# Two banks for the down products of a feed-forward, and a later place for one block of values in an attention

**Profile.** The page is one execution under the profiler, slowest core; times in us unless marked ns, Lnnn a source line. Parts: engine busy times, 40 slices in busy tenths (PEclk is TensorE's granted clock), DMA queues, the critical chain, the costliest instruction groups (busy, mean ns, idle before and its releaser), DMA issues.

```text
span 1105.1 us, 16075 instructions
## 1 busy us (share of the span) xinstructions
PE 1039.6 (94%) x6100; PEld 419.5 (38%) x6100; DVE 740.2 (67%) x1196; ACT 683.6 (62%) x1144; POOL 169.8 (15%) x119
## 2 busy tenths in 40 slices
PE   9799999988999999999999999999999979999998
PEld 5233333335433333333333334443334323334443
DVE  2688327346999999999999721034899997971110
ACT  4787525346088888888888774357676855724331
POOL 0222631006000001000000000000333341440000
PEclk9999999999999999999999999999999999999999
DMA  8000000038870321303000000000000000000000
GB/s 274 1 1 1 0 1 0 0 125 239 264 135 3 66 43 26 64 4 65 8 4 7 9 1 1 0 1 0 1 0 1 1 0 1 1 10 1 9 10 9
DMA packets 30243, 38.37 MB, mean 35 GB/s; under 512 B 7004, under 2 KB 21340, under 8 KB 29784
## 3 DMA queue, kind: packets, MB, share of 16 engines
q1 hardware_dynamic: 30168, 37.36, 13.1%
HBM read 23.23 MB, written 13.86 MB: 34 GB/s over the span
## 4 chain that ended last, share of the span: by engine, by line
PE 60%; DVE 13%; ACT 7%; issue 2%; DVEq 0%; ACTq 0%
PE PS L1536 17%; PE PS L1059 10%; PE PS L1035 6%; DVE ffn L947 6%; ACT arena L1069 3%; PE PS L1521 2%; PE PS L1524 2%; PE PS L937 2%; PE PS L1547 2%; DVE PS L1084 2%; PE PS L1603 2%; PE PS L1101 1%; ACT arena L1075 1%; PE PS L1713 1%; PE PS L1002 1%
## 5 line engine op out<-in xcount | busy, mean ns | idle before, releaser
L1069 ACT ACTIVATE arena<-PS 128x384 f32<-128x384 f32 (+1 forms) x512 | 257.9, 547 | 81.5 <-PE PS L1035 68.9
L947 DVE CUSTOM_DVE_ANT_0 ffn<-PS,XP 128x1024 bf16<-128x1024 f32 x256 | 301.3, 1217 | 6.7 <-PE PS L937 5.0
L937 PE MATMUL PS<-arena 48*128 48x512 bf16 (+3 forms) x704 | 172.3, 323 | 5.6 <-DVE MX L947 5.5
L1035 PE MATMUL PS<-arena 50*128 50x512 bf16 (+3 forms) x640 | 169.2, 317 | 1.7 <-ACT arena L1069 1.7
L1059 PE MATMUL PS<-arena 128*32 128x256 f32 x2048 | 162.1, 392 | 1.4 <-ACT arena L1080 0.5
L1566 ACT ACTIVATE arena<-PS,w_scl 128x512 f32<-128x512 f32 x64 | 43.6, 687 | 125.8 <-PE PS L1536 125.6
L1536 PE MATMUL PS<-arena,w_h1T 128*128 128x512 f32 x256 | 115.4, 594 | 0.3 <-DVE arena L1575 0.3
L1536 PE MATMUL PS<-arena,w_h2T 128*128 128x512 f32 x256 | 115.0, 594 | 0.0
L1035 PEld LDWEIGHTS PS<-arena 50*128 50x128 bf16 x640 | 49.4, 93 | 101.6 <-ACT arena L1069 65.9
L1750 DVE TENSOR_TENSOR_SCAN arena<-arena 128x512 f32<-128x512 f32 x64 | 81.6, 1275 | 2.7 <-ACT arena L1734 2.5
L1536 PEld LDWEIGHTS PS<-arena,w_h1T 128*128 128x128 f32 x256 | 48.3, 190 | 59.4 <-issue 54.0
(11 more groups left out here) (233 smaller groups left out, 1575.7 us busy)
## 6 DMA issues: line engine op xcount, KB each, us to landing
arena<-scr SPq DMA_DIRECT2D x64, 192.0 KB, 5.4
scr<-arena SPq DMA_DIRECT2D x16, 384.0 KB, 4.6
scr<-arena SPq DMA_DIRECT2D x16, 256.0 KB, 4.2
scr<-arena SPq DMA_DIRECT2D x16, 128.0 KB, 3.0
XP<-xT SPq DMA_DIRECT2D x1, 1024.0 KB, 4.9
w_h1T<-h1T SPq DMA_DIRECT2D x1, 1024.0 KB, 7.2
w_h2T<-h2T SPq DMA_DIRECT2D x1, 1024.0 KB, 8.4
out_xT<-XR SPq DMA_DIRECT2D x4, 256.0 KB, 2.2
```

The source lines that it names most:

```text
L937: mm = t.matmul(PS[:, bank, k0 - lo:k1 - lo], packed(m, g, v, slice(q * P, (q + 1) * P), KP), packed(m, g, 2 + v, slice(k0, k1), KP), star ...
L947: v.tensor_tensor_reduce(JUNK[:, u % 2, :], PS[:, bank:bank + 2, :].rearrange("p a b -> p (a b)"), STRIP[:, at:at + S], 1.0, -3.0e38, ALU. ...
L1035: mm = t.matmul(PS[:, score_bank(T, i), at:at + b_ - a_], packed(n, g, 2 + v, slice(kt * P, (kt + 1) * P), KP + MROWS), packed(n, g, v, sl ...
L1069: nc.scalar.activation(PT[:, T % 2, score_head(T, i), a0_:a1_], PS[:, score_bank(T, i), a0_:a1_], ACT.Exp).then_inc(s_free, 1)
```

**Old kernel.**

| what | value |
|---|---|
| median of three runs | 1106.72 us |
| the profiled execution's own time | 1106.86 us |
| its span in the trace | 1105.1 us |
| TensorE (PE) busy | 1039.6 us, 94% |
| VectorE (DVE) busy | 740.2 us, 67% |
| ScalarE (ACT) busy | 683.6 us, 62% |
| granted TensorE clock, mean of the span | 0.995 |
| granted TensorE clock, 43 to 46 us | 1.00 |
| granted TensorE clock, 49 to 51 us | 0.50 |
| feed-forward's down products, both uses | lines 590, first at 138.2 us, last at 229.3 us |

**Task.**

```python
# first attention, 16 heads of 8, a dilated window
q, k, v = split(x @ qkv_w.T + qkv_b)
q = q / (norm(q) + EPS); k = k / (norm(k) + EPS)
attn = softmax(where(allowed, q @ k.T, -inf))
out = (attn @ v) @ out_w.T + out_b
# feed-forward (int weights, scaled by 1/127), hidden width 384
h = silu(x @ wg.T) * (x @ wu.T)
out = h @ wd.T
# order of the first layer: x += attention; x += feed-forward; x += gated scan; x += feed-forward
```

**Change tried.** In the feed-forward, the down products of the first chunk of a round go to bank 5 and those of the second to bank 4, VectorE reads them there, and the wait of the second asks only for what the first one asked. In the first attention the fifth block of values of the next chunk is issued behind the denominator and value products instead of ahead of them, and in chunk 0, at window 4, three matmuls of 256 columns that nobody reads are put where it stood, into bank 6.

```diff
                     if c > 0 and w == 4:
                         a0_project_pe(t, c - 1, (2, 3))
-                    if c + 1 < NCH and w == 4:
-                        a0_v_pe(t, c + 1, 1)
+                    if c == 0 and w == 4:
+                        unread_pe(t, 3, 6)
                 if n > 0:
                     a0_values_pe(t, n - 1)
+                if c + 1 < NCH and w == 4:
+                    a0_v_pe(t, c + 1, 1)
...
                 stage = (1, 3)[use]
-                t.wait_ge(x_ready, 1 + NCH * stage + c)
+                t.wait_ge(x_ready, 1 + NCH * stage + (c - j))
                 for b in range(NJ0):
-                    mm = t.matmul(PS[:, 4, :], ffn0[:, 2 * HID0 + b * P:2 * HID0 + (b + 1) * P], F0_H[:, j, b, :],
+                    mm = t.matmul(PS[:, 5 - j, :], ffn0[:, 2 * HID0 + b * P:2 * HID0 + (b + 1) * P], F0_H[:, j, b, :],
                                   start=(b == 0), stop=(b == NJ0 - 1))
...
-                    v.tensor_tensor(dst, PS[:, 4, :], XP[:, chunk(c)], ALU.add).then_inc(x_ready, 1)
+                    v.tensor_tensor(dst, PS[:, 5 - j, :], XP[:, chunk(c)], ALU.add).then_inc(x_ready, 1)
                 else:
-                    v.tensor_tensor(XR[:, chunk(c)], PS[:, 4, :], XR[:, chunk(c)], ALU.add).then_inc(x_ready, 1)
+                    v.tensor_tensor(XR[:, chunk(c)], PS[:, 5 - j, :], XR[:, chunk(c)], ALU.add).then_inc(x_ready, 1)
```

**Forecast.** TensorE was taken to bound the kernel in both places; 4.8 us (feed-forward) plus 1.6 us (first attention) made 6.4 us off 1106.72 us, forecasting 1100.3 us, with a range of 1098.6 to 1102.8 us.

**Outcome.** Run time went down by 0.65%.

The changed kernel takes 1100.08 us (median of nine runs), the kernel before 1107.03 us in the same comparison: a ratio of 0.9935, with a 95% interval of 0.9917 to 0.9952, or 7.2 us (1 - 0.9935, times 1107 us) with 5.3 to 9.2 us around it. The forecast was 1100.3 us.

The account below looks back on a forecast made before the run.

Parts of the forecast that it names:

- its sum of 6.4 us: Whole kernel: 4.8 us from the feed-forward plus 1.6 us from the first attention, off 1106.72 us.
- Each round loses a wait of 1.0 us and 0.2 us of filling, 4.8 us in all, and nothing gives it back: Feed-forward, four rounds: with two banks the second down products follow at once, saving 1.20 us a round, 4.8 us kept.
- The fifth block's wait of 2.25 us and the half clock behind it go; the next scores start 1.6 us earlier: First attention, first chunk: moved behind the products, the block waits for nothing; next scores near 50.3 us instead of 51.9 us.
- In the later chunks the block's wait is 0.3 us and VectorE's chain sets the next start, so they bring nothing: First attention, later chunks: the block's wait is only 0.3 us and VectorE sets the next start; nothing counted.
- The unread matmuls cost nothing ahead of the mask, and the clock is kept: First attention, first chunk: three unread matmuls, about 1.3 us, fit before the mask ends at 47.54 us; clock kept.

**Why the prediction was right, and where it was off.**

The main cause is the feed-forward's shared bank. TensorE had to wait for VectorE's sum between the two groups of down products of each of four rounds. With two banks the two feed-forward stretches shrank by 2.5 us and 2.4 us, 4.9 us together, of 7.1 us in all stretches that the change touches and of 7.2 us measured (ratio 0.9935, 0.9917 to 0.9952). With this part alone the same two stretches shrank by the same amounts; the whole kernel then took 1102.37 us, ratio 0.9968, which is 3.5 us (2.2 to 4.9 us). That the forecast of 1100.3 us came within 0.2 us of the measured 1100.08 us is in part luck: its sum of 6.4 us was 0.7 us short of the stretches, and eight of the changed kernel's nine executions spread over 5 us.

Point by point:

- *Each round loses a wait of 1.0 us and 0.2 us of filling, 4.8 us in all, and nothing gives it back.* Right: 4.9 us. The two groups ran as one 5.31 us run of products, and the next round followed at once, so that from the first down product to what follows the second group it took 5.15 us instead of 6.39 us. The changed kernel's profiled execution did lose 0.8 us at a transfer ahead of the second attention, but the feed-forward part alone did not (36.2 us for that stage, 36.3 us before), and two kernels that came there about 5 us later than the changed one waited 0.9 and 1.1 us, so this wait comes and goes apart from the gain. The wait was read in the right place: TensorE was the engine on the path on both sides of it. With unread matmuls of 1.3 us in place of each wait of 1.2 us, the kernel was 5.4 us slower than the changed one by the ratios (about 2 us either way), and 5.3 us by the executions of both at a mean granted clock of 0.998, so the time of these four places counts in full. The Trainium skill's page "PSUM — Partial Sum Buffer", in its summary of rules for kernel authors, has a reader of PSUM work on another bank than the running matmul, or at least on another quadrant; the trace agrees that the two then run side by side (VectorE's sum at 137.92 us lies within the run of products).
- *The fifth block's wait of 2.25 us and the half clock behind it go; the next scores start 1.6 us earlier.* The mechanism was right, the size too small: 1.9 us. With the 1.03 us added by which this trace runs ahead, the denominators started at 47.69 us (forecast 47.65 us) and the value products at 48.73 us (forecast 48.8 us). The error lies behind them: I had 1.5 us from the start of the value products to the next scores, and it took 1.31 us (0.89 us until the block started and 0.42 us for the block), less than the recorded durations, 0.96 and 0.49 us, because these overlap the next start.
- *In the later chunks the block's wait is 0.3 us and VectorE's chain sets the next start, so they bring nothing.* This is the step that failed. VectorE does set the next start behind the second chunk, where TensorE's wait for the residual sum grew from 0.24 us to 0.53 us. Behind the third chunk no such sum is waited for, and the block's wait of 0.33 us became a gain of 0.3 us. The stretch as a whole shrank by 2.2 us against the 1.6 us of the forecast.
- *The unread matmuls cost nothing ahead of the mask, and the clock is kept.* Both happened, but they aren't needed for it. Their 1.3 us come from the pace of such instructions, one of twice the columns every 0.43 us, and not from its recorded 592 ns, part of which overlaps the next; where three of them took the place of the feed-forward's wait they took 1.30 us from start to start. Without them TensorE idled for 1.65 us, the granted clock stayed at 1.00, and the kernel took 1099.27 us, ratio 0.9933. I had expected half clock there, and was wrong. With them but with the block at its old place the stretch came to 96.6 us, so that 1.6 us of the 2.2 us are the half clock (1.2 GHz behind the wait of 2.25 us), which either part removed in the traces taken, and 0.6 us are the order's own. Why the clock stayed behind 1.65 us of idle time and fell behind 2.25 us, no run here shows.

What isn't settled: the attention part alone, whose stretch is 2.2 us shorter, took 1106.98 us, ratio 1.000 (0.9988 to 1.0011), while by the ratios it adds 3.7 us (0.9968 less 0.9935) on top of the feed-forward part. Its two executions at a mean granted clock of 0.998 took 1103.35 and 1103.54 us, less than any of 27 of the kernel before in that series (from 1103.98 us), but seven of its twelve had 0.993 or 0.994. The traces show a source of scatter of that size in lines that nobody changed. Near 650 us TensorE is thinly busy (0.90 us of 2 us in the changed kernel) and near 900 us it waits for 3.9 us; behind both the granted clock falls to half, near 650 us not in every execution, and for different lengths. The time goes with it: 1.7 us less from the first score unit to the end in the changed kernel's profiled execution than in the one before, and 2.0 us more in that of the attention part alone. That this alone made the tie was argued from single traces, not shown. Delaying everything by 4.7 us cost 6.6 us by the ratios, and four added delays of 1.3 us cost 5.4 us, each with about 2 us either way, so it stays open whether the time at which these stretches come decides. The agreement of the measured 7.2 us with the 7.1 us of the stretches is thus better than one kernel's scatter lets one expect, and partly luck.

**What to carry to other kernels.**

A wait of the bounding engine for the drain of a PSUM bank cost its whole length and a little behind it here, 1.0 us and 0.2 us, once a round; look for it in the line's view, multiply by the rounds, and check that the engine is on the path on both sides. When an engine's clock falls behind a wait, ask first whether the wait can be shortened by order alone before filling it with work that nobody reads. Judge a change of a few microseconds by its own stretch in the trace as well as by the whole time, since the whole carries the scatter of every other stretch; it helps to compare executions of equal mean granted clock too.

**What the runs showed of the hardware.**

The same idle place in the same code was followed by half clock for different times: behind the wait of 2.25 us in the first attention TensorE was back at full clock at 52 us in one execution and still at half clock until past 53 us in another, and the stretches of the attention came to 98.2 us and 99.4 us. With the idle time at that place cut to 1.65 us by order alone, the clock stayed at 1.00 in the execution profiled.

Late in the kernel it was the same: near 655 us half clock was granted for over 6 us in four traces, for 3 to 4 us in three (the kernel before, the whole change without unread matmuls, and with everything later), and not at all in the changed kernel's. Mean granted clocks and times go together: the changed kernel's executions at a mean of 0.998 took 1097.4 to 1097.9 us, those at 0.993 and 0.994 took 1102.4 to 1102.5 us, a spread of 5 us that is as large as the change's main term. The Trainium skill's page "TensorE: Matmul & The Clock Gate", in its section "What's actually happening", says that the number of slow matmuls at a kernel's start varies between runs of one kernel. The traces agree by the starts: behind the same seven opening matmuls, begun at 1.36 us and without a recorded wait, the next matmul starts at 7.49 us in the kernel before and at 6.50 us in the changed one, and the first scores at 28.6 us and 27.6 us. The rows of the granted clock read 1.00 there in both, so the pace alone shows it.
